# A rebuilt two-block gated attention kernel on eight cores: fp32 probabilities multiplied in 32-column products, key blocks and mask chain in another order, identity matrices made on GpSimd, small early transfers

## The chip, the cores and the metric

The kernel runs on all 8 cores of one Trainium2 chip. No core talks to another: each takes one half (256 tokens) of one of the four sequences and the whole context of that sequence. The metric is the device time of the slowest core, in microseconds (us); the median of three runs is compared.

## The reference

Four residual blocks follow each other. Per core x has 256 rows of 128 numbers, the context 154 rows, the mask 256 x 154.

```python
x = x + tanh(g_xattn[0]) * L0_xattn(layernorm(x), ctx, mask)   # 16 heads of 8, softmax over 154 keys, then @ Wu + bu
x = x + tanh(g_ffn[0])   * L0_ffn(layernorm(x))                # 8 experts 128 -> 256 -> 128, silu, top 2 of softmax
x = x + tanh(g_xattn[1]) * L1_xattn(layernorm(x), ctx)         # one head, K_hat = cos(K @ Wr + br), softmax, @ V
x = x + tanh(g_ffn[1])   * L1_ffn(layernorm(x))                # bf16 -> e4m3 -> 128x128 product -> bf16 + bias
```

## The kernel before

The 256 rows are two tiles of 128 tokens, s = 0 and 1. Every engine has its own program, and the order within it is written out by hand in the table ORDER (lines 282 to 307): a step is written `name:tile:part`, and engines wait for each other only by semaphores. So a step stands behind everything ahead of it in the list of its engine.

**Start.** SP issues nine loads (lines 317 to 325), ACT two (554, 555: context with the key weights, and the query and value weights). The identity matrix comes with a transfer of its own (`consts`, line 319). DVE spreads the weights into `wk_x` and `wq_x` (603), PE makes keys (838), ACT and DVE split them into an f16 high part and the rest (457, 628), and DVE copies four blocks into the block-diagonal `kdiag` (635). POOL computes the inverse deviation (356) and the mask bias (380, 381) after the tensor that waits for `consts` (340).

**First attention.** Per tile there are four head groups g. Step `row` (PE, 897 and 898) makes the scores of all 154 keys with queries on the partitions: two products of q with keys, two of the identity with the bias, all with 128 rows and 308 columns. DVE takes the maximum (675), PE turns it (`max`, 913), DVE adds it to the query stack (683). Step `sc` (PE, 931 and 937) makes the scores again with keys on the partitions, in five units u: four for the first 128 keys of four heads each, the fifth for the remaining 26 keys of all heads, stacked as 104 rows. ACT takes the exponential twice per unit, once in fp32 and once in f16 (506, 507); POOL or DVE subtract to a low f16 part (`lo`, 427 or 670); step `av` (PE, 956) uses each probability block of 128 x 128 as the weights and the 17 columns of values, ones and low values as the moving operand: four heads times two parts, eight f16 products a unit. Its output has queries on the partitions, so after division (711, 713) it is turned on PE (`att_t`, 968) and copied on ACT (511) before the projection (`proj`, 975).

**Experts.** x1 is normalised (578 to 588), turned (988), split into f16 parts (526, 731). `up` takes 12 f16 products (1011 to 1013) a group of four, and its weights are split by ACT (478, 480) and POOL (441). `down` takes four fp32 products a pair of experts (1029); DVE adds them (761). Each fp32 product stands in the profile as two instructions.

**Second attention and FP8 layer** (the tail): x2 is turned (1037), multiplied (1044), exponential (545), turned (1050), times v1 (1057), added (795), normalised to bf16 (588), turned (1063), rounded to e4m3 on DVE (808, 594 to 598), multiplied (1069; 1071 adds what lies beyond the range of e4m3), and scaled, biased and stored (815 to 817, 328). Between them stand `warm` steps: zero products of 512 columns (1078) that keep the array occupied.

Of the kernel before, what the change touches and what calls it, by code (L numbers as in the profile page):

```python
# [9 lines left out]
P = 128  # L10
# [15 lines left out]
VC = 2 * DK + 1  # L26
# [14 lines left out]
def columns(parts):  # L41
    at, cols = 0, {}
    for name, n in parts:
# [7 lines left out]
CTX_COLS, CTX_N = columns([("wk1", P), ("wr1", P), ("wv1", P), ("bv1", P), ("bk1", 1), ("br1", 1)])  # L51
REST_COLS, REST_N = columns([("wu0", P), ("bu0", P), ("wq1_t", P), ("bq1", 1), ("wg", E_N), ("g", 4), ("s", 2)])


CONST_COLS, CONST_N = columns([("ident", P), ("iota", E_N), ("one", 1), ("k_part", 1), ("q_part", 1),
                               ("own_head", HG)])


def flamingo_half(nc, x, ctx_wk, mask, w_first, w_ctx, w_rest, w1, w2, kern, kbias, consts, out):
    S, D = x.shape  # L60
    T = ctx_wk.shape[1] - P
    ST = S // P
    T0 = P
    TR = T - T0
    RB = HG * TR
    TH = T // 2
    UNITS = NG + 1
    assert D == P and ST == 2 and RB <= P and T % 2 == 0

    x_v = x.rearrange("(s p) d -> p s d", p=P)  # L70
    out_v = out.rearrange("(s p) d -> p s d", p=P)
    mask_v = mask.rearrange("(s p) t -> p s t", p=P)

    with ExitStack() as stack:
# [13 lines left out]

        first_sb = sb("first_sb", [P, FIRST_N], F32)
        ctxw_sb = sb("ctxw_sb", [P, CTX_N], F32)  # L90
        rest_sb = sb("rest_sb", [P, REST_N], F32)
        c_sb = sb("c_sb", [P, CONST_N], F32)
# [10 lines left out]
        kern_sb = sb("kern_sb", [P, P], BF16)  # L103
        kbias_sb = sb("kbias_sb", [P, P], BF16)
# [3 lines left out]
        half_gate = sb("half_gate", [P, 2], F32)  # L108
# [6 lines left out]

        ctx_wk_sb = sb("ctx_wk_sb", [P, T + P], F32)
        ctx_sb, wk0 = ctx_wk_sb[:, 0:T], ctx_wk_sb[:, T:T + P]
        ctx_rest = sb("ctx_rest", [P, HG, TR], F32)
# [3 lines left out]
        krest = sb("krest", [P, NG, HG, TR], F16)  # L122
        v_all = sb("v_all", [P, P], F32)
        vaug = sb("vaug", [P, H, VC], F16)
        v_rest = sb("v_rest", [P, P], F32)
        v_own = sb("v_own", [P, NG, HG, DK], F32)
        vrest = sb("vrest", [P, NG, HG, VC], F16)
# [9 lines left out]
        wq_stats = sb("wq_stats", [P, 6], F32)  # L137
        wq_mv = sb("wq_mv", [P, 2], F32)
        wq_c = sb("wq_c", [P, P], F32)
        bq_khat = sb("bq_khat", [P, T], F32)  # L140
        bq_rows = sb("bq_rows", [P, P], F32)
        v1_raw = sb("v1_raw", [P, 2, D], F32)
        v1 = sb("v1", [P, 2, D], F32)


        x_sb = sb("x_sb", [P, ST, D], F32)
        x_bu = sb("x_bu", [P, ST, D], F32)
        mask_sb = sb("mask_sb", [P, ST, T], I32)
        kept = sb("kept", [P, ST, T], BF16)
# [3 lines left out]
        bias_rest = sb("bias_rest", [P, ST, HG, TR], BF16)  # L153
# [24 lines left out]
        top_f = sb("top_f", [P, ST, 2], F32)  # L178
# [3 lines left out]
        pick = sb("pick", [P, ST, 2, E_N], F32)  # L182
        wx = sb("wx", [P, ST, E_N], F32)
# [7 lines left out]
        r1g = sb("r1g", [P, ST], F32)  # L191
# [5 lines left out]
        fv, fc, fw, fo = (sb(n, [P, ST + 1, P], F32) for n in ("fv", "fc", "fw", "fo"))  # L197
        over = sb("over", [P, ST + 1, P], BF16)
# [11 lines left out]
        ident = cst("ident")  # L210
# [10 lines left out]
        TURNB = (2, 3)  # L221
# [37 lines left out]
        dve_step, pool_step, bias_ready, rest_bias_ready, score_mm, probs_ready = sems(
            "dve_step pool_step bias_ready rest_bias_ready score_mm probs_ready")  # L260
        probs_lo_ready = [[sem(f"probs_lo_ready_{s}_{u}") for u in range(UNITS)] for s in range(ST)]
# [3 lines left out]
         att_ready, att_tr, att_t_ready, y0_mm) = tile_sems(  # L265
# [9 lines left out]
        def listed(text):  # L275
# [25 lines left out]
                up:0:3 gate:1 up:1 up:1:1 x2_t up:1:2 wqk up:1:3 s1 p1_t x2_t:1 s1:1 p1_t:1  # L301
# [855 lines left out]
```

## Time and profile before

| | us |
|---|---|
| median of three runs | 70.12 (70.11 to 70.91) |
| profiled execution: span of the slowest core | 68.2 |
| spans of the eight cores | 65.9 to 68.2 |
| busy in that span: PE / DVE / ACT / POOL | 50.1 / 50.4 / 30.8 / 30.4 |

The profile is one execution, shown for the slowest core, core 2. PE is TensorE's products and PEld its weight loads, DVE is VectorE, ACT is ScalarE, POOL is GpSimd, SP issues transfers. Busy time of PE overlaps itself, since products are pipelined: what a product costs in a stream is the distance between the starts of two neighbours, not its own duration. PEclk is TensorE's granted clock as a share of 2.4 GHz.

### The profile page before, as it was taken

To read this page: it belongs to the slowest core of one execution; us is meant where nothing else is said; L and a number is where in the kernel's file an instruction comes from. 1 tells how busy PE (TensorE), PEld (TensorE's weight loads), DVE (VectorE), ACT (ScalarE), POOL (GpSimd) and SP (SyncE) were. 2 spreads that over 40 slices of the span, in tenths; PEclk is the share of its full clock that TensorE was granted. 3 is DMA by queue.
4 is the path that set the end of the run, shared out by engine and by line. 5 is a ranking of instruction groups with operands and counts; after the bars stand their busy time and mean duration, and the time that the engine had idled before them with its cause. 6 is when DMAs were issued, how large, how long until landed. Compare 5 with 4: busy or idle time off the path is not lost.

```text
span 68.2 us, 1269 instructions; the slowest of 8 cores (65.9 to 68.2 us)
## 1 busy us (share of the span) xinstructions
PE 50.1 (73%) x436; PEld 38.1 (56%) x436; DVE 50.4 (74%) x154; ACT 30.8 (45%) x70; POOL 30.4 (45%) x53
## 2 busy tenths in 40 slices
PE   5958297777992778850399999999999844997020
PEld 2308196435561657610379999999999623560000
DVE  3559599788899989998875559167778687747850
ACT  0800437796999095960084970460984013200000
POOL 6001896990996999274995081000020032503500
PEclk9999999999999999999555599988888875555555
DMA  0998999920000000000000000000000000000101
GB/s 0 220 157 210 261 304 355 334 74 0 0 10 0 0 5 0 5 10 0 0 0 0 0 0 0 0 0 10 0 0 0 0 0 0 0 0 0 38 0 38
DMA packets 2133, 3.47 MB, mean 51 GB/s; under 512 B 464, under 2 KB 1744, under 8 KB 1872
## 3 DMA queue, kind: packets, MB, share of 16 engines
q1 hardware_dynamic: 1840, 3.12, 16.4%
q10 hardware_dynamic: 288, 0.28, 1.7%
q8 instruction: 3, 0.05, 0.3%
q14 instruction: 2, 0.02, 0.1%
HBM read 3.27 MB, written 0.13 MB: 50 GB/s over the span
## 4 chain that ended last, share of the span: by engine, by line
PE 38%; DVE 33%; DMA 13%; issue 4%; SPq 3%; ACT 3%; POOL 1%
DMA w_sb<-w 13%; PE ps L1029 12%; DVE neg_max L675 4%; DVE probs_lo L670 4%; PE ps L1011 4%; PE ps L1013 3%; PE ps L1012 3%; PE ps L1078 2%; PE ps L956 2%; DVE stats L578 2%; DVE x_bu L690 2%; DVE xn L588 2%; DVE kern_r L598 2%; PE ps L968 2%; POOL rstd L356 1%
## 5 line engine op out<-in xcount | busy, mean ns | idle before, releaser
L356 POOL TENSOR_TENSOR rstd<-var_e,half_neg 128x1 f32<-128x1 f32 (+1 forms) x7 | 4.4, 634 | 17.5 <-DVE var_e L584 17.5
L1029 PE MATMUL ps<-w_sb,h_sb 128*128 128x128 f32 x64 | 9.2, 298 | 0.0
L1078 PE MATMUL ps<-const-float32-0.0 128*128 128x512 bf16 x20 | 8.6, 581 | 0.8 <-PEq L1149 0.8
L1029 PEld LDWEIGHTS ps<-w_sb,h_sb 128*128 128x128 f32 x64 | 8.6, 212 | 0.0
L427 POOL TENSOR_TENSOR probs_lo<-probs,probs_hi 128x512 f16<-128x512 f32 (+1 forms) x5 | 5.9, 1195 | 3.7 <-ACT probs_hi L507 3.7
L1013 PE MATMUL ps<-xn_hi,w_lo 128*128 128x128 f16 x32 | 7.3, 253 | 0.0
L1012 PE MATMUL ps<-xn_lo,w_hi 128*128 128x128 f16 x32 | 7.3, 252 | 0.0
L1011 PE MATMUL ps<-xn_hi,w_hi 128*128 128x128 f16 x32 | 7.2, 250 | 0.0
L506 ACT ACTIVATE probs<-ps 128x512 f32<-128x512 f32 (+1 forms) x10 | 6.0, 604 | 2.5 <-PE ps L937 2.5
L675 DVE TENSOR_REDUCE neg_max<-ps 128x4 f16<-128x616 f32 x8 | 6.2, 801 | 0.7 <-PE ps L898 0.6
L761 DVE SCALAR_TENSOR_TENSOR acc<-ps,wx,acc 128x128 f32<-128x128 f32 x14 | 4.9, 350 | 1.6 <-PE ps L1029 1.3
L507 ACT ACTIVATE probs_hi<-ps 128x512 f16<-128x512 f32 (+1 forms) x10 | 6.1, 608 | 0.0
L441 POOL TENSOR_TENSOR w_lo<-w_s,w_hi 128x512 f16<-128x512 f32 x4 | 4.6, 1156 | 2.7 <-ACT w_s L480 2.7
L897 PE MATMUL ps<-kdiag,qst 128*128 128x308 f16 x16 | 4.4, 294 | 0.8 <-DVE qst L662 0.4
L536 ACT ACTIVATE h_sb<-ps 128x512 f32<-128x512 f32 x8 | 4.7, 596 | 0.1
L1078 PEld LDWEIGHTS ps<-const-float32-0.0 128*128 128x128 bf16 x20 | 2.5, 134 | 3.5 <-issue 3.2
L898 PE MATMUL ps<-bias_st,identb 128*128 128x308 bf16 x16 | 4.4, 293 | 0.0
L670 DVE TENSOR_TENSOR probs_lo<-probs,probs_hi 128x512 f16<-128x512 f32 (+1 forms) x5 | 4.1, 825 | 0.0
L956 PE MATMUL ps<-vaug,probs_hi 128*128 128x17 f16 x32 | 2.4, 172 | 2.3 <-DVE probs_lo L670 2.3
L1011 PEld LDWEIGHTS ps<-xn_hi,w_hi 128*128 128x128 f16 x32 | 3.7, 116 | 0.1
L931 PE MATMUL ps<-identb,bias_st 128*128 128x512 bf16 x8 | 3.1, 382 | 0.9 <-DVE qst L683 0.8
L1012 PEld LDWEIGHTS ps<-xn_lo,w_hi 128*128 128x128 f16 x32 | 3.7, 114 | 0.2
(186 smaller groups left out, 131.9 us busy)
## 6 DMA issues: line engine op xcount, KB each, us to landing
w_sb<-w SPq DMA_DIRECT2D x2, 1024.0 KB, 10.3
ctxw_sb<-w_ctx SPq DMA_DIRECT2D x1, 257.0 KB, 5.3
rest_sb<-w_rest SPq DMA_DIRECT2D x1, 199.5 KB, 6.4
mask_sb<-mask SPq DMA_DIRECT2D x1, 154.0 KB, 3.7
ctx_wk_sb<-ctx_wk ACTq DMA_DIRECT2D x1, 141.0 KB, 3.0
x_sb<-x SPq DMA_DIRECT2D x1, 128.0 KB, 3.2
first_sb<-w_first ACTq DMA_DIRECT2D x1, 128.0 KB, 3.6
out<-x SPq DMA_DIRECT2D x2, 64.0 KB, 1.6
```

What stands on the lines that cost most here:

```text
L356: nc.gpsimd.tensor_tensor(rstd[:, n, t], var_e[:, n, t], half_neg[:, t], ALU.pow).then_inc(rstd_ready[s], 1)
L427: nc.gpsimd.tensor_tensor(probs_lo[0:rows, s, u, :], probs[0:rows, s, u, :], probs_hi[0:rows, s, u, :], ALU.subtract).then_inc(probs_lo_re ...
L506: nc.scalar.activation(probs[0:rows, s, u, :], src, ACT.Exp)
L507: nc.scalar.activation(probs_hi[0:rows, s, u, :], src, ACT.Exp).then_inc(probs_ready, 1)
L670: nc.vector.tensor_tensor(probs_lo[0:rows, s, u, :], probs[0:rows, s, u, :], probs_hi[0:rows, s, u, :], ALU.subtract).then_inc(probs_lo_re ...
L675: nc.vector.tensor_reduce(neg_max[:, s, g, :].rearrange("p (j r) -> p j r", r=ROWS)[:, :, MROW], quarters(ROWB + 2 * (g % 2)), X, ALU.max, ...
L761: nc.vector.scalar_tensor_tensor(out=acc[:, s, e % 2, :], in0=ps[:, DOWNB[v % 2], D * (e % 2):D * (e % 2) + D], scalar=wx[:, s, e:e + 1], ...
L1011: nc.tensor.matmul(o, w1_hi[:, f, :], xn_hi[:, s, :], start=True, stop=False)
L1012: nc.tensor.matmul(o, w1_hi[:, f, :], xn_lo[:, s, :], start=False, stop=False)
L1013: last = nc.tensor.matmul(o, w1_lo[:, f, :], xn_hi[:, s, :], start=False, stop=True)
L1029: last = nc.tensor.matmul(ps[:, DOWNB[v % 2], D * (e % 2):D * (e % 2) + D], h_sb[:, s, 2 * e + c, :], w2_sb[:, 2 * e + c, :], start=(c == ...
L1078: nc.tensor.matmul(bank(idle), zero.broadcast_to([P, P]), zero.broadcast_to([P, 4 * P]), start=True, stop=True)
```

## The change

The whole kernel is rewritten in its details. What bears on time:

- **Values times probabilities.** ACT takes one exponential a unit, in fp32; there is no f16 copy, no low part and no `lo` step. `av` now has the values as weights (128 rows, 32 columns, fp32) and the probabilities as the moving operand (128 x 128, fp32). A unit has eight such products: one for the values and one for the sums, for each of four heads, and head j writes PSUM partitions 32j to 32j+31. Columns that aren't needed are zero. The output already has features on the partitions, so `att_t` and its copy go, and the projection follows the division.
- **Row scores.** The two query-key products have 64 rows each (partitions 0 to 63 and 64 to 127) in place of 128; the two bias products stay.
- **Fifth unit of scores.** 16 products of 128 columns, each writing 26 partitions, in place of four.
- **Start.** `consts` travels with the context; x and the mask are laid out on the host so that each partition is one run of bytes; two transfers fewer. POOL makes a matrix of column minus row and compares it with zero to get the identity. ACT spreads the weights, makes the f16 and bf16 identities, copies one of the four key blocks; DVE has three. The mask is used as it came: DVE takes one maximum over it, POOL compares and multiplies. The fifth unit's key copy is gone.
- **Elsewhere.** `x_bu` goes from DVE to POOL, the centred weights from DVE to a PE product (`cen`) copied by ACT. The second block's values (`v1`) are multiplied after the last exponential, with the gate folded in. In the tail the overflow product becomes a scale per row made on POOL, the gate step after the reciprocal is gone, and the `warm` steps stand elsewhere: 20 products before, 28 after.

```diff
 "tensor": listed("""
-    warm:7:8 kx vx xn0_t kc xn0_t:1 v1 q q:0:1 q:1 z row row:0:1 row:0:2 max row:0:3 sc sc:0:1
-    max:0:1 row:1 sc:0:2 sc:0:3 av row:1:1 sc:0:4 row:1:2 max:1 row:1:3 av:0:1 sc:1 av:0:2 av:0:3
-    sc:1:1 av:0:4 max:1:1 att_t sc:1:2 sc:1:3 av:1 proj sc:1:4 av:1:1 warm:7:4 av:1:2 av:1:3 xn1_t
-    av:1:4 up gate att_t:1 up:0:1 proj:1 up:0:2 down down:0:1 up:0:3 xn1_t:1 down:0:2 up:1 gate:1
-    up:1:1 down:0:3 wqk up:1:2 x2_t up:1:3 down:1 s1 down:1:1 down:1:2 p1_t down:1:3 o1 x2_t:1 s1:1
-    xq warm:7:1 p1_t:1 warm:7:3 o1:1 y1 warm:7:4 xq:1 y1:1
+    warm:7:9 kx xn0_t vx xn0_t:1 q q:0:1 q:1 row kc row:0:1 z cen max row:0:2 row:0:3 sc sc:0:1 row:1
+    av max:0:1 row:1:1 row:1:2 sc:0:2 av:0:1 row:1:3 max:1 sc:0:3 sc:0:4 av:0:2 av:0:3 av:0:4 sc:1
+    sc:1:1 max:1:1 proj av:1 sc:1:2 sc:1:3 av:1:1 sc:1:4 xn1_t av:1:2 av:1:3 av:1:4 up up:0:1 wqk
+    proj:1 gate v1 up:0:2 down up:0:3 xn1_t:1 down:0:1 gate:1 up:1 down:0:2 down:0:3 up:1:1 up:1:2
+    x2_t down:1 s1 up:1:3 down:1:1 down:1:2 down:1:3 p1_t o1 x2_t:1 warm:7:2 s1:1 warm:7:3 xq p1_t:1
+    warm:7:2 o1:1 y1 warm:7:3 warm:7:4 xq:1 warm:7:5 y1:1
 "vector": listed("""
-    norm0 kx vx mask wq xn0 xn0_t k_rows k_dve:0:1 k_dve:0:3 k_dve k_dve:0:2 q q:0:1 row row:0:1 q:1
-    max row:0:2 row:0:3 max:0:1 row:1 x_bu row:1:1 lo:0:3 max:1 row:1:2 scales row:1:3 attn max:1:1
-    lo:1 wq_c lo:1:1 w_fp8 proj norm1 lo:1:2 xn1 lo:1:4 xn1_t attn:1 gate pick proj:1 norm1:1 down
+    norm0 mask rq xn0 xn0:1 k_rows k_dve k_dve:0:1 q k_dve:0:2 vr q:0:1 row row:0:1 q:1 max row:0:2
+    scales row:0:3 row:1 max:0:1 row:1:1 max:1 row:1:2 row:1:3 attn max:1:1 proj norm1 xn1 xn1_t
+    w_fp8 attn:1 proj:1 norm1:1 gate xn1:1 pick xn1_t:1 down down:0:1 down:0:2 gate:1 down:0:3 pick:1
...
 "scalar": listed("""
-    kx xn0_t:1 q kc q:0:1 vblocks w_up z x_bu q:1 w_up:0:1 sc sc:0:1 sc:0:2 sc:0:3 sc:0:4 w_up:0:2
-    sc:1 sc:1:1 att_t sc:1:2 sc:1:3 sc:1:4 xn1_t khat gate att_t:1 up w_up:0:3 up:0:1 up:0:2 xn1_t:1
+    wk wq idents kx xn0_t xn0_t:1 vhi q k_act:0:3 q:0:1 q:1 kc gates z cen sc sc:0:1 w_up w_up:0:1
+    sc:0:2 sc:0:3 sc:0:4 w_up:0:2 sc:1 sc:1:1 sc:1:2 sc:1:3 xn1_t sc:1:4 khat w_up:0:3 up up:0:1 wqk
...
 "gpsimd": listed("""
-    norm0 bias bias:1 w_gate bias_r k_rest vblocks w_up lo lo:0:1 lo:0:2 lo:0:4 zred lo:1:3 norm1
-    w_up:0:1 w_fp8 w_up:0:2 w_up:0:3 norm1:1 norm2 norm2:1 norm3 xq norm3:1 xq:1
+    ident norm0 centre bias x_bu sums bias:1 bias_r zred w_lo w_lo:0:1 w_lo:0:2 norm1 w_gate w_fp8
+    w_lo:0:3 norm1:1 norm2 v1 norm2:1 norm3 xq norm3:1 xq:1
...
+            nc.gpsimd.iota(diag[:, :], [[1, P]], base=0, channel_multiplier=-1).then_inc(diag_set, 1)
...
+                nc.gpsimd.tensor_scalar(ident[:, :], diag[:, :], 0.0, 1.0, ALU.is_equal, ALU.mult).then_inc(ident_set, 1)
...
+            def residual(*_):
+                pool.wait_ge(gates_set, 1)
+                settled(nc.gpsimd.tensor_scalar(g_bu[:, :], w_r("bu0"), gates[:, 0:1], None, ALU.mult))
+                nc.gpsimd.tensor_tensor(x_bu[:, :, :], x_sb[:, :, :], g_bu[:, :].unsqueeze(1).broadcast_to([P, ST, D]),
...
-                nc.scalar.activation(probs[0:rows, s, u, :], src, ACT.Exp)
-                nc.scalar.activation(probs_hi[0:rows, s, u, :], src, ACT.Exp).then_inc(probs_ready, 1)
+                nc.scalar.activation(probs[:, s, u, :], bank(SCB + n % 2), ACT.Exp).then_inc(probs_ready, 1)
...
                 for i in range(2):
-                    nc.tensor.matmul(o, qst[:, s, g, :], kdiag[:, g, 2 * i:2 * i + 2, :], start=True, stop=False)
+                    r = slice(half * i, half * i + half)
+                    nc.tensor.matmul(o[:, 2 * i:2 * i + 2, :], qst[r, s, g, :], kdiag[r, g, 2 * i:2 * i + 2, :],
+                                     start=True, stop=False)
...
+                        for g in range(NG):
+                            last = nc.tensor.matmul(o[ROWS * g:ROWS * g + TR, P * j:P * j + P], kdiag[:, g, j, T0:T],
+                                                    qst[:, s, g, :], start=False, stop=(j == HG - 1),
...
-                    for part in (probs_hi, probs_lo):
-                        last = nc.tensor.matmul(o[:, at], part[0:rows, s, u, P * a:P * a + P], v,
+                for part in range(2):
+                    for j in range(HG):
+                        r = slice(ROWS * j, ROWS * j + ROWS)
+                        at = P * u + ROWS * j
+                        if u < NG:
+                            v = v_col[:, at:at + ROWS] if part == 0 else one_col[:, ROWS * u:ROWS * u + ROWS]
+                        else:
+                            v = vrest_col[:, j, :] if part == 0 else onerest_col[:, :]
+                        last = nc.tensor.matmul(o[r, P * part:P * part + P], v, probs[:, s, u, P * j:P * j + P],
...
-                nc.tensor.matmul(ps[:, L1B[s], P:2 * P], xq_t[:, s, :], kern_q[:, :], start=True, stop=False)
-                pe.wait_ge(over_ready[s], 1)
-                nc.tensor.matmul(ps[:, L1B[s], P:2 * P], over[:, s, :], kern_q[:, :], start=False, stop=True
+                nc.tensor.matmul(ps[:, L1B[s], P:2 * P], xq_t[:, s, :], kern_q[:, :], start=True, stop=True
```

## Rows read from the trace of the kernel before

**Rows 1.** Busy time in four stretches of core 2 (us; x instructions), PEclk: granted clock

```profile
core 2: us, PE busy (x) PEld busy (x) DVE busy (x) ACT busy (x) POOL busy (x), PEclk, DMA share, GB/s
...
15.30:35.10 19.80, 13.03 (x164) 8.96 (x165) 17.81 (x39) 12.26 (x26) 14.12 (x18) 0.93 0.01 2
35.10:40.00 4.90, 4.90 (x47) 4.83 (x47) 3.04 (x16) 3.79 (x9) 2.08 (x4) 0.59 0.00 0
40.00:53.70 13.70, 13.70 (x140) 13.61 (x140) 9.13 (x38) 6.36 (x15) 1.81 (x3) 0.86 0.01 1
53.70:68.20 14.50, 7.26 (x27) 3.75 (x25) 9.47 (x35) 1.17 (x4) 3.39 (x7) 0.55 0.03 9
```

**Rows 2.** Chain that ended last, first attention: start us, us, what

```profile
17.07 0.13 PE ps L897
...
23.17 0.39 PE ps L931
23.56 0.22 PE ps L937 x4
23.78 0.39 PE ps L956 x16
...
29.48 1.12 DVE kern_r L598
...
33.83 0.61 DVE probs_lo L670
```

**Rows 3.** Timeline of the start: start us, us, engine, line, operation

```profile
4.84 0.17 DVE L584 TENSOR_SCALAR var_e<-mv 128x2 f32<-128x2 f32 x1
4.92 0.36 DVE L603 TENSOR_SCALAR wk_x<-ctx_wk_sb 128x384 f32<-128x384 f32 x1
...
6.55 0.30 POOL L340 CAST vrest<-c_sb 128x16 f16<-128x16 f32 x1 [4.71 <-DMA c_sb<-consts]
...
6.86 0.71 POOL L356 TENSOR_TENSOR rstd<-var_e,half_neg 128x2 f32<-128x2 f32 x1
...
9.24 1.95 PE L860 MATMUL ps<-xn_t,wq_x 128*128 128x128 f32 x16
...
9.72 1.55 DVE L635 COPY kdiag<-k_st 32x616 f16<-32x616 f16 x4
...
12.58 1.51 DVE L675 TENSOR_REDUCE neg_max<-ps 128x4 f16<-128x616 f32 x2 [0.40 <-PE ps L898]
...
13.64 0.19 ACT L472 ACTIVATE gates<-rest_sb 128x4 f32<-128x4 f32 x1
...
15.36 0.39 PE L931 MATMUL ps<-identb,bias_st 128*128 128x512 bf16 x1 [0.40 <-DVE qst L683]
```

**Rows 4.** Groups by form: count | busy us, mean ns | idle before

```profile
L675 DVE TENSOR_REDUCE neg_max<-ps 128x4 f16<-128x616 f32 x8 | 6.2, 801 | 0.7 <-PE ps L898 0.6
L761 DVE SCALAR_TENSOR_TENSOR acc<-ps,wx,acc 128x128 f32<-128x128 f32 x14 | 4.9, 350 | 1.6 <-PE ps L1029 1.3
...
L670 DVE TENSOR_TENSOR probs_lo<-probs,probs_hi 128x512 f16<-128x512 f32 x4 | 3.4, 862 | 0.0
...
L690 DVE SCALAR_TENSOR_TENSOR x_bu<-rest_sb,gates,x_sb 128x128 f32<-128x128 f32 x2 | 2.4, 1243 | 0.0
L956 PE MATMUL ps<-vaug,probs_hi 128*128 128x17 f16 x32 | 2.4, 172 | 2.3 <-DVE probs_lo L670 2.3
...
L398 POOL TENSOR_SCALAR z_arg<-z_k 128x154 f32<-128x154 f32 x1 | 1.1, 1052 | 0.0
```

**Rows 5.** Chain that ended last, experts and tail: start us, us, what

```profile
36.60 1.06 PE ps L968 x4
...
40.04 1.84 PE ps L1029 x16
...
58.32 1.28 PE ps L1078 x3
...
65.14 0.12 PE ps L1071
```

More of the change, by code:

```diff
@@ L50, with flamingo_half @@
 FIRST_COLS, FIRST_N = columns([("wq0", P), ("wv0", P)])
[L51 to L62, printed above, removed]
+CTX_COLS, CTX_N = columns([("wk1", P), ("wr1", P), ("wv1", P), ("bk1", 1), ("br1", 1)])
+REST_COLS, REST_N = columns([("wu0", P), ("bu0", P), ("wq1", P), ("bq1", 1), ("wg", E_N), ("g", 4), ("s", 2), ("bv1", P)])
+CONST_COLS, CONST_N = columns([("iota", E_N), ("one", 1), ("k_part", 1), ("q_part", 1), ("own_group", NG)])
+def flamingo_half(nc, x, ctx_wk, mask, w_first, w_ctx, w_rest, w1, w2, kern, out):
+    D = P
+    ST = x.shape[1] // D
+    T = ctx_wk.shape[1] - P - CONST_N
     T0 = P
     TR = T - T0
-    RB = HG * TR
     TH = T // 2
     UNITS = NG + 1
-    assert D == P and ST == 2 and RB <= P and T % 2 == 0
-    x_v = x.rearrange("(s p) d -> p s d", p=P)
+    assert ST == 2 and TR <= ROWS and T % 2 == 0
     out_v = out.rearrange("(s p) d -> p s d", p=P)
-    mask_v = mask.rearrange("(s p) t -> p s t", p=P)
     with ExitStack() as stack:
@@ L470, in gate_values, with second_values @@
+            def second_values(*_):
+                act.wait_ge(v1_mm, 1)
+                act.wait_ge(gates_set, 1)
+                nc.scalar.activation(v1[0:TH, :, :],
+                                     ps[0:TH, VB, 2 * P:2 * P + 2 * D].rearrange("p (c d) -> p c d", d=D), ACT.Copy,
+                                     scale=gates[0:TH, 2:3]).then_inc(v1_copied, 1)
             def gate_values(*_):
@@ new lines, in weighted_v @@
+                o = av_place(s)
+                for part in range(2):
+                    for j in range(HG):
+                        r = slice(ROWS * j, ROWS * j + ROWS)
+                        at = P * u + ROWS * j
+                        if u < NG:
+                            v = v_col[:, at:at + ROWS] if part == 0 else one_col[:, ROWS * u:ROWS * u + ROWS]
+                        else:
+                            v = vrest_col[:, j, :] if part == 0 else onerest_col[:, :]
+                        last = nc.tensor.matmul(o[r, P * part:P * part + P], v, probs[:, s, u, P * j:P * j + P],
+                                                start=(u == 0 and part == 0), stop=(u == NG and part == 1),
@@ L961, in weighted_v @@
                     last.then_inc(av_mm[s], 1)
-            def turn_att(s, _):
-                pe.wait_ge(max_done[ST - 1], NG)
-                pe.wait_ge(att_ready[s], 2)
-                for part in range(2):
-                    last = nc.tensor.matmul(turn_place(s, 0), att[:, s, part, :], ident, start=(part == 0),
-                                            stop=(part == 1))
-                last.then_inc(att_tr[s], 1)
             def project(s, _):
```

496 lines of the change are left out of this document (242 added, 254 removed).

## The prediction

> **What bounds the kernel now.** I read the busy times by stretch first, then the chain that ended last, then the timeline of the start, then the groups by form. In the first attention, 15.3 to 35.1, DVE is busy 17.8 of 19.8 us and PE only 13.0, although PE's figure counts overlaps [rows 1]. The chain says the same: from 25.2 to 34.4 it hardly leaves DVE, and its last link is a low part, 0.61, that the last value products wait for [rows 2]. Because PE waits there, its clock is low afterwards: 0.59 of 2.4 GHz in the first 4.9 us of the experts, where PE is busy all the time [rows 1]. From 40.0 to 53.7 PE is the bound with a clock of 0.86. From 53.7 on nothing is full; it is a chain of small DVE steps with PE at 0.55 [rows 1]. So the attention is worth DVE time, the experts PE time and clock, the tail latency.
>
> **The start.** The first inverse deviation could begin at 5.0, when its variance is there, but POOL stands until 6.85 behind the tensor that waits for `consts` [rows 3]. Without that transfer the power (0.71) ends at 5.7 in place of 7.6. The rest of that chain is as before, and ends later than it might since ACT now has the key copy and the copy of xn0 in one queue; I take query products at 7.2 against 9.24, 2.0 earlier. Key weights on ACT are as early as on DVE (4.92). One of four key blocks, 0.37 each (1.55 for four), leaves DVE. The first maximum moves from 12.58 to about 10.4, and `sc` from 15.36 to 13.2, since what lies between is the same but for q:1: **-2.15**. Bounds: POOL's iota and comparison are shown by no row; between 0 and 1.05 each, the longest POOL operation of such a size [rows 4]. At 1.05 each behind four more fills the identity is ready near 5.5, just before its use, so 0 to 0.8 is at stake, and I take 0.2 of it as already in my 7.2. The term is -1.3 to -2.6.
> A new wait: POOL's `x_bu` stands behind the gates, made from the rest of the weights, and `bias:1` and the fifth unit's bias stand behind `x_bu`. The gates were made at 13.6 only because ACT had other work [rows 3]. They now come ahead of the weight splits, near 11.6; with two sums and two bias steps POOL is through by about 14, when `row:1` wants its bias. I cost it at 0; if ACT is late by 1 us, `row:1` is too, and as much is lost.
>
> **DVE in the attention.** Gone are the two `x_bu` (2.4), DVE's five low parts (four of them 3.4) [rows 4], the centred weights and one of three steps of each division. Those x_bu show a second price: 1.24 for a step whose like takes 0.35 [rows 4], while POOL worked. Eight maxima of 0.80 stay, 6.4 [rows 4]. With shifts and the query part DVE has about 8.3 us from the first maximum to the last, so by 19 to 20 it is through if PE keeps up. DVE is no longer the bound. ACT was busy 12.3 of 19.8 us [rows 1] and now takes one exponential where it took two, so it isn't either. PE is.
> The Trainium skill (SBUF — State Buffer, "SBUF: two separate sides") says that a DVE operation with two SBUF inputs and a GpSimd one exclude each other; the trace agrees with 1.24 against 0.35. By it the DVE steps left there, which read PSUM, keep their price; the sum already has them so.
>
> **PE in the attention.** Prices of a stream at the full clock: 308 columns 0.13, four times 128 columns 0.22, 16 value products 0.39, so 0.20 a unit [rows 2]; an fp32 instruction of 128 columns 1.84 / 16 = 0.115, two to a product, 0.23 [rows 5].
> New value unit: eight fp32 products. No row shows products that fill only 32 columns. Above: each takes its full time, 8 x 0.23 = 1.84. Below: four heads at once, 2 x 0.23 = 0.46. I take the middle one: products are issued in order, and the second instruction of a head must wait for its first on the same columns, so only neighbouring heads overlap, one instruction time a product: 8 x 0.115 = 0.92, and 0.03 for the change of shape, 0.95. Ten units: 9.5, against 2.0 before.
> Row scores: before 4 x 0.13 = 0.53; the two with 64 rows together 0.40, one after the other 0.53; six units in this stretch, 2.4 to 3.2, taken 2.4. Fifth unit of scores: 0.22 for the bias and 16 x 0.055 = 0.9 alone, 0.2 together; I take 1.1, twice. Four-head units 0.44, eight of them, 3.5. Three turns 0.3, projection and turn of xn1 0.35. Sum 9.5 + 2.4 + 2.2 + 3.5 + 0.65 = 18.3.
> Laid out by the new order from 13.2, with `row:1` to `row:1:3` held a little by DVE's maxima while value units fill in: the fourth unit of tile 0 goes near 21, tile 0's division near 22.5, tile 1's units 22.5 to 30.5. That is 17.3 from `sc` to `up`, about a microsecond under the sum because two row steps are done ahead. Before it was 35.1 - 15.35 = 19.8: **-2.5**. Tile 0's chain of norm and turn (about 4 us) lies beside tile 1's units. If the low bound holds the term is -6; with the high one it is +7.4.
>
> **Experts.** 35.1 to 53.7. At full clock PE's work is 4.9 x 0.59 + 13.7 x 0.86 = 14.7 us [rows 1]. Less the turn of tile 1's attention, 1.06 at half clock, 0.5 [rows 5]; more the second values, four instructions, 0.45: 14.6. PE no longer idles ahead of it, so I take the clock of the busy stretch, 0.86, throughout: 17.0 against 18.55, **-1.5**. At 0.81 it is 18.0, at 1.0 14.6.
>
> **Tail.** The overflow product, 0.12, goes [rows 5]; the row scale on POOL, three small steps, lies beside DVE's five steps of rounding. Three `warm` steps held the products with v1 for 1.28 [rows 5]; there are two now, but more elsewhere (seven, then five) that may hold the last turn and product. A better clock shortens fp32 turns. I take **-0.4**, between -1.5 and +1.
>
> **The sum.** 68.2 - 2.15 - 2.5 - 1.5 - 0.4 = 61.65. The median of the runs, 70.12, lies 1.9 over the profiled span; with the same on top: **63.6 us**.
>
> **Rivals.** (1) All four heads run at once: a unit 0.5, 4 us less in the attention, of which DVE's chain and the waits keep 0.8: 60.4. For it: nothing in the data of one head touches another's columns. Against: the order of issue. Chance 0.22.
> (2) Changing the shape of the array costs. A value product of 17 columns takes 172 ns from end to end while its successors start every 25 [rows 2, 4]; if each change between full, 64-row and 32-column products empties the array, 0.15 is laid bare, and some 28 changes from `sc` on make 4.2, of which I have 0.3 plus slack: 67.0. Chance 0.14. The Trainium skill (TensorEngine Tiling (Array Packing), "Key Properties") says that changing the tiling mode drains TensorE and that tiles operate in parallel; no row of the kernel before can show either.
> (3) The other side: 32-column products don't overlap. A unit 1.84, ten units 8.9 us more than my 9.5: up at 39.5 or later, 72.5; with changes of shape 74. It decides from a unit of 0.95 + 6.5 / 10 = 1.6 upward. For it: weights and data of a full-size fp32 product never overlap with the next one's here. Chance 0.17.
> (4) The change does little: start and attention are freed, but POOL's wait for the gates, or ACT's queue with the weight splits between `sc:0:1` and `sc:0:2`, holds tile 1 by 4 us or more: 69.5. Against: ACT stood idle 7.5 of 19.8 us even with two exponentials a unit [rows 1], and PE has a value unit and rows to fill such a hole. Chance 0.05.
>
> **How the numbers follow.** My forecast has 0.42, rival 1 0.22, 2 0.14, 3 0.17, 4 0.05. The range must hold 0.8: from rival 1 with a good clock, 59.5, to rival 2 with the late start, 69.0; it leaves out rival 3 and the edges. The forecast's own range is 61.5 to 66. A difference of 2%, 1.4 us, is about what a measurement can tell from none. Faster by over 2% (under 68.7): forecast, rivals 1 and 2, less a little: 0.77. Slower: rival 3, 0.16. Within: 0.07.
>
> **What would show it.** In the profile after: POOL's first power near 5, first maximum near 10.4. The distance between starts of neighbouring value products of one unit: 0.115 an instruction pair is my step, 0.05 is rival 1, 0.23 rival 3; a gap of 0.15 at each change of shape is rival 2. DVE's idle time in the attention should be named after PE. `up` near 30.5, its clock over 0.8 from the first product. Wrong above all if the value products are serial, or if PE waits on another engine in the middle of the attention.

## The result and the profile after

The changed kernel takes **58.53 us** (median of six runs, 58.25 to 59.04) against 69.89 for the kernel before beside it: ratio **0.845** (0.839 to 0.851). The direction was forecast; 63.6 us and the range from 59.5 were too high. A second sample, taken with the experiments, gave 59.07 us, ratio 0.843 (0.8375 to 0.848).

In some executions the cores of one half of the chip show a lower clock and take longer, so of e11 and e12 below only cores 4 to 7 are read and of e4, in the comparisons of stages, only cores 0 to 3; these three and e2 have no interval and stand with their medians.

The stages, as means over the eight cores of one profiled execution each, in us. The marks are the start of the first maximum, the first `sc` product, the first `up` product, the end of the last `acc` step and the end of the issue of the last store. The prediction ended the experts at 53.7, 0.7 us ahead of the last `acc` on core 2 (54.39), so its last two forecasts match these stages only roughly.

| | first max | `sc` | `sc` to `up` | `up` to last `acc` | tail | end |
|---|---|---|---|---|---|---|
| before | 12.64 | 15.30 | 19.73 | 18.43 | 11.56 | 65.02 |
| after | 10.71 | 13.89 | 14.16 | 16.13 | 10.64 | 54.82 |
| difference | -1.93 | -1.41 | -5.57 | -2.30 | -0.92 | -10.20 |
| forecast | -2.2 | -2.15 | -2.5 | -1.5 | -0.4 | -6.55 |

The slowest span went from 68.2 to 56.8, 1.2 more than the means, because the slowest core before lay 1.6 behind the mean and the slowest one after only 0.4. Half of the gain, and 3.1 of the 3.65 us by which the stages were missed, are in the attention.

Busy time by stretch of the kernel after, core 4 (the slowest): attention, start of the experts, rest of them, tail. It answers to [rows 1].

```profile
core 4: us, PE busy (x) PEld busy (x) DVE busy (x) ACT busy (x) POOL busy (x), PEclk, DMA share, GB/s
14.20:28.40 14.20, 13.80 (x261) 8.81 (x259) 8.87 (x23) 9.49 (x18) 9.74 (x19) 1.00 0.01 2
28.40:33.30 4.90, 4.90 (x69) 4.74 (x66) 3.80 (x15) 4.29 (x12) 2.37 (x4) 1.00 0.02 5
33.30:44.20 10.90, 10.65 (x121) 10.09 (x118) 8.31 (x34) 5.75 (x13) 1.88 (x3) 1.00 0.01 3
44.20:56.80 12.60, 7.39 (x36) 3.51 (x36) 9.18 (x36) 1.37 (x5) 3.03 (x9) 0.90 0.03 10
```

DVE fell from 17.8 of 19.8 us to 8.9 of 14.2, PE is the bound with 13.8 of 14.2, and the granted clock, 0.59 at the start of the experts before, is 1.00 throughout them.

The chain that ended last, attention of the kernel after, core 4 (start us, us, what):

```profile
15.29 0.24 PE ps L899 x2
15.53 0.37 PE ps L902 x2
15.90 0.57 PE ps L968 x16
16.47 0.22 PE ps L918 x2
...
20.29 0.34 PE ps L945 x16
20.62 1.39 PE ps L968 x48
22.04 0.97 DVE inv_sum L694
23.03 0.30 DVE att_t L695
...
26.72 0.26 PE ps L991
26.98 1.50 PE ps L968 x48
```

Where [rows 2] go from DVE step to DVE step, this chain hardly leaves PE. Value products are L968: 48 instructions in 1.39 us are three units, **0.46 a unit** of 16, where I had 0.95. A unit that stands alone between products of another shape takes 0.57, and a row unit (L899 and L902) 0.61.

The start, in the timeline of the kernel after, core 4; the rows answer to [rows 3].

```profile
4.56 2.23 PE L828 MATMUL ps<-ctx_wk_sb,wk_x 128*128 128x154 f32 x8
...
4.85 0.72 POOL L353 TENSOR_TENSOR rstd<-var_e,half_neg 128x2 f32<-128x2 f32 x1 [1.24 <-DVE var_e L610]
...
5.65 0.20 DVE L656 SCALAR_TENSOR_TENSOR rstd_q<-any_kept,rstd 128x2 f32<-128x2 f32 x1
...
6.89 0.77 ACT L450 ACTIVATE k_hi<-ps,ctx_wk_sb 128x616 f16<-128x616 f32 x1 [0.59 <-PE ps L828]
...
7.70 0.85 DVE L629 SCALAR_TENSOR_TENSOR k_st<-k_hi,ctx_wk_sb,ps 128x616 f16<-128x616 f16 x1 [1.20 <-ACT k_hi L450]
...
10.36 0.31 PE L899 MATMUL ps<-kdiag,qst 64*128 64x308 f16 x2 [0.35 <-DVE kdiag L644]
...
11.07 1.67 DVE L675 TENSOR_REDUCE neg_max<-ps 128x4 f16<-128x616 f32 x2 [0.26 <-PE ps L902]
...
11.97 0.61 POOL L366 TENSOR_SCALAR g_bu<-rest_sb,gates 128x128 f32<-128x128 f32 x1 [4.49 <-ACT gates L497]
...
12.93 0.27 PE L918 MATMUL ps<-ident,neg_max 128*128 128x128 f16 x2 [0.35 <-ACT z_k L530]
...
14.25 0.38 PE L936 MATMUL ps<-identb,bias_st 128*128 128x512 bf16 x1
```

The power comes at 4.85, as forecast, and ends at 5.57, 2.0 ahead of [rows 3]. But the first row of scores waits for `kdiag`, the end of the key chain: keys, `k_hi`, `k_st`, four block copies. On this core the eight key products took 2.23 us, against 1.31 in the kernel before's slowest core; on core 7 of the same execution they took 1.57, with a granted clock of 1.00 on both cores, and the first maximum came at 10.40. POOL waited 4.49 us for the gates, which cost nothing visible: `bias:1` began at 13.60 and its row units ran in the stream.

### The profile page after: what moved, and what is told of

Its sections match the earlier page's. It is cut to its first block, busy times and chain, and to the rows that moved or that the text cites. A ratio compares the mean times of both kernels' runs of the same rounds, so it can differ in the third digit from the quotient of the medians.

```text
span 56.8 us, 1466 instructions; the slowest of 8 cores (55.9 to 56.8 us)
## 1 busy us (share of the span) xinstructions
PE 49.2 (87%) x546; PEld 34.9 (61%) x546; DVE 39.7 (70%) x128; ACT 28.5 (50%) x65; POOL 24.6 (43%) x54
## 4 chain that ended last, share of the span: by engine, by line
PE 69%; DVE 19%; issue 3%; ACT 2%; POOL 1%; DVEq 0%; ACTq 0%
PE ps L1032 13%; PE ps L968 9%; PE ps L1080 8%; PE ps L902 5%; PE ps L828 4%; PE ps L899 3%; PE ps L1014 3%; PE ps L936 3%; PE ps L1016 3%; PE ps L1015 3%; PE ps L941 2%; DVE inv_sum L694 2%; DVE kdiag L644 2%; DVE stats L604 2%; DVE k_st L629 2%
## 5 line engine op out<-in xcount | busy, mean ns | idle before, releaser
L353 POOL TENSOR_TENSOR rstd<-var_e,half_neg 128x1 f32<-128x1 f32 (+1 forms) x7 | 4.1, 583 | 16.3 <-DVE var_e L610 16.3
L536 ACT ACTIVATE probs<-ps 128x512 f32<-128x512 f32 x10 | 5.6, 596 | 5.1 <-PE ps L941 5.1
L1032 PEld LDWEIGHTS ps<-w_sb,h_sb 128*128 128x128 f32 x64 | 7.6, 192 | 0.2 <-issue 0.2
L1014 PE MATMUL ps<-xn_hi,w_hi 128*128 128x128 f16 x32 | 5.7, 219 | 0.0
L1016 PE MATMUL ps<-xn_hi,w_lo 128*128 128x128 f16 x32 | 5.7, 219 | 0.0
L1015 PE MATMUL ps<-xn_lo,w_hi 128*128 128x128 f16 x32 | 5.7, 219 | 0.0
L902 PE MATMUL ps<-bias_st,identb 128*128 128x308 bf16 x16 | 3.5, 299 | 0.0
L968 PE MATMUL ps<-probs,v_col 128*32 128x128 f32 x64 | 3.3, 280 | 0.0
L968 PE MATMUL ps<-probs,one_col 128*32 128x128 f32 x64 | 3.2, 273 | 0.0
L1016 PEld LDWEIGHTS ps<-xn_hi,w_lo 128*128 128x128 f16 x32 | 3.1, 98 | 0.0
L941 PE MATMUL ps<-qst,kdiag 128*128 128x128 f16 x32 | 3.1, 219 | 0.0
L941 PEld LDWEIGHTS ps<-qst,kdiag 128*128 128x128 f16 x32 | 2.5, 98 | 1.0
```

Source lines behind the costliest of these rows:

```text
L536: nc.scalar.activation(probs[:, s, u, :], bank(SCB + n % 2), ACT.Exp).then_inc(probs_ready, 1)
L902: last = nc.tensor.matmul(o[:, 2 * i:2 * i + 2, :], identb[:, :], bias_st[:, s, :].unsqueeze(1).broadcast_to([P, 2, T]), start=False, stop ...
L941: last = nc.tensor.matmul(o[:, P * j:P * j + P], kdiag[:, u, j, 0:T0], qst[:, s, u, :], start=False, stop=(j == HG - 1), skip_group_check= ...
L968: last = nc.tensor.matmul(o[r, P * part:P * part + P], v, probs[:, s, u, P * j:P * j + P], start=(u == 0 and part == 0), stop=(u == NG and ...
L1014: nc.tensor.matmul(o, w1_hi[:, f, :], xn_hi[:, s, :], start=True, stop=False)
L1015: nc.tensor.matmul(o, w1_hi[:, f, :], xn_lo[:, s, :], start=False, stop=False)
```

## The experiments

**The kernel after again, and its row scores at 128 rows.** The first is a second sample; the second undoes the 64-row products.

```diff
-nc.tensor.matmul(o[:, 2 * i:2 * i + 2, :], qst[r, s, g, :], kdiag[r, g, 2 * i:2 * i + 2, :], ...
+nc.tensor.matmul(o[:, 2 * i:2 * i + 2, :], qst[:, s, g, :], kdiag[:, g, 2 * i:2 * i + 2, :], ...
```

> The changed kernel once more, as the partner of the three others on the same chip. All theories: 58.5 us, within 0.5.

> The changed kernel with the query-key products of the row scores taken back to 128 rows. The changed kernel's trace shows 0.60 to 0.61 us of PE a row unit (0.24 to the bias products, 0.37 to the next step) where 0.53 stood before. Theory A (each change of shape empties the array, about 0.11, and a row unit pays it twice to save one product of 0.13): the unit falls to 0.53, its bias pair from 0.37 to 0.26, and the time by 0.3 to 0.6 us. Theory B (the two 64-row products only follow each other, and there is no price for the change): the query-key pair 0.26, the bias pair still 0.37, the time up by 0.1 to 0.2 us.

Measured: 59.07 us, and 59.08 with 128 rows (ratios 0.843, and 0.845 with 0.832 to 0.857). From `sc` to `up` it is 13.94 instead of 14.16 on every core, and a row unit takes 0.53 again; the 0.2 us don't show in the medians. By the distances between starts on core 4, the 64-row pair ran together (0.24 for both, against 0.26), but what stands ahead of it lost more: a bias pair takes 0.37 when a 64-row pair follows and 0.26 when a 128-row pair does. So the pair saves 0.02, and the change of shape into it costs 0.1. Behind a 64-row pair and ahead of a full-size product (17.46 us) the bias pair takes 0.28.

**Order of issue inside a value unit.** The loops over heads and over values/sums change places.

```diff
-for part in range(2):
-    for j in range(HG):
+for j in range(HG):
+    for part in range(2):
```

> The changed kernel with the loops of the value products swapped: for each head values and then sums, so that neighbours now share their 32 columns. Theory A (my step of the prediction, order of issue binds: a product that shares columns with the one ahead waits for it): a value unit grows from 0.46 to between 0.8 and 0.95, the time by 2.5 to 4.5 us. Theory B (a product waits only for its own columns and later ones pass): the unit stays at 0.46, the time within 0.3.

Measured: 59.45 us; the profiled execution took 59.06. `sc` to `up` is 14.31, +0.15. The timeline of core 4 shows two units behind the fifth unit of scores (the names of the groups do not follow the new order; the distances do):

```profile
20.29 0.41 PE L945 MATMUL ps<-qst,kdiag 128*26 128x128 f16 x16
20.52 0.44 PE L968 MATMUL ps<-probs,v_col 128*32 128x128 f32 x8
20.74 0.44 PE L968 MATMUL ps<-probs,one_col 128*32 128x128 f32 x8
20.96 0.46 PE L968 MATMUL ps<-probs,v_col 128*32 128x128 f32 x8
```

Eight instructions still take 0.22. My step let a product overlap only with its neighbour in the queue; then the order of the sixteen would have shown in ten units. It shows as 0.015 a unit. The order of issue does not bind.

One reading is left: a product of 32 columns might simply take a quarter of the time, one after the other. The starts in the trace of the kernel after speak against it. The value products under way at 20.55 us, core 4:

```profile
20.45 0.28 PE L968 MATMUL ps<-probs,v_col 128*32 128x128 f32 x4
```

Each of these four, one for each head, lasts 0.27 us, and together they last 0.28: their starts are 3 ns apart. The next four start 0.109 us after them, which is what one full-size fp32 instruction takes in a stream (0.11, below). In this run, head by head, each head's own instructions start 0.109 apart too.

**All value products over 128 columns.** Weights of 128 columns instead of 32, each product writing all partitions, the weights of the sums filled with ones; attention's values and sums are then mixtures of heads, so this run's time stands for an array that is never shared.

```diff
-v = v_col[:, at:at + ROWS] if part == 0 else one_col[:, ROWS * u:ROWS * u + ROWS]
+v = v_col[:, P * u:P * u + P] if part == 0 else one_col[:, 0:P]
...
-last = nc.tensor.matmul(o[r, P * part:P * part + P], v, ...
+last = nc.tensor.matmul(o[:, P * part:P * part + P], v, ...
```

> The kernel after, with every product of the value step made 128 columns wide instead of 32, so each takes the whole array and no two can run at once. The instructions, their number and their order stay; attention's values and sums come out as mixtures of heads, so the output is not the reference's. Theory A, four 32-column products run at once: a unit of 16 instructions goes from 0.45 to 16 x 0.115 = 1.84 us, ten of them add 13.9, and with the engine at 87% busy nearly all of it shows: span 68 to 71, sc to up 26 to 28. Theory B, the products were already one after another and the 0.45 comes of something else (short 128-column moving rows): under 2 us more.

Measured: **71.06 us**, ratio 1.025 (1.020 to 1.031); `sc` to `up` 26.75 against 14.16. The timeline of core 4:

```profile
15.52 1.05 PE L968 MATMUL ps<-probs,v_col 128*128 128x128 f32 x8
16.40 1.06 PE L968 MATMUL ps<-probs,one_col 128*128 128x128 f32 x8
17.30 0.28 PE L918 MATMUL ps<-ident,neg_max 128*128 128x128 f16 x2
```

The same 16 instructions take 1.78 us instead of 0.46, four times as long, 0.11 each. This is rival 3 built by hand (72.5 by my sum). With the starts above it shows that in the changed kernel four heads share the array at a time.

**The kernel before without its low parts.** One exponential a unit, f16 probabilities only, value products as before with half their number, no `lo` step on VectorE or GpSimd; the output lacks the low part.

```diff
-                nc.scalar.activation(probs[0:rows, s, u, :], src, ACT.Exp)
...
-                    for part in (probs_hi, probs_lo):
+                    for part in (probs_hi,):
...
-                norm0 bias bias:1 w_gate bias_r k_rest vblocks w_up lo lo:0:1 lo:0:2 lo:0:4 zred lo:1:3 norm1
+                norm0 bias bias:1 w_gate bias_r k_rest vblocks w_up zred norm1
```

> The kernel before without the low parts of the probabilities: one exponential a unit, in f16, no subtraction on POOL and DVE, four value products a unit in place of eight. It leaves out what the low part adds to the precision. Theory A (DVE, and the low parts above all, bound the first attention): the first product of the experts starts 4 to 6 us earlier, near 30, with PE's idle stretch of 30 to 35 gone, the clock in the first 5 us of the experts rises from 0.59 to over 0.8, and the time falls by 5 to 8 us. Theory B (the value products' order and the start set the attention): the time falls by under 2.5 us.

Measured: **62.94 us** (62.4 to 63.34) against 69.26 (68.96 to 70.44) beside it. `sc` to `up` is 14.23. So leaving out the low part alone, with the old products, old start and old tail, brings 6.3 of the 11.4 us. Yet the bound is another one. Busy time from `sc` to `up` on core 0 of this run, columns as above:

```profile
15.30:29.40 14.10, 10.79 (x123) 7.63 (x125) 11.14 (x34) 7.68 (x15) 7.00 (x14) 1.00 0.01 2
```

One group of the same stretch (count | busy us, mean ns | idle before):

```profile
L689 DVE SCALAR_TENSOR_TENSOR x_bu<-rest_sb,gates,x_sb 128x128 f32<-128x128 f32 x2 | 0.6, 345 | 0.0
```

PE is at 10.8, DVE at 11.1, and the chain that ended last lies on DVE from 20.3 to 26.4, then on POOL's power and DVE's norm, 1.18. So without the low part DVE, not PE, is still what `up` waits for. In the changed kernel DVE has 8.9 and PE 13.8. Both come to 14.2 by different ways. And `x_bu`, 1243 ns in [rows 4], takes 345 here, though POOL is busy beside it too: on this core with a step of one input (`z_part`, 18.04 to 18.64, over `x_bu` from 18.21 to 18.56). On core 4 of this run the second `x_bu` takes 622 beside a step of two inputs (`z_red`, 18.52 to 19.04), and in the kernel before both lie beside `probs_lo`, also of two inputs; each of these three ends about 0.14 behind POOL's step. So DVE's step waited for POOL's steps of two inputs and hardly for those of one; the prediction's sentence on SBUF has any GpSimd operation, and here the traces differ from it.

**The clock of the experts.** The kernel before with nine more unused products in the idle time ahead of `up`.

```diff
-warm:7:4 av:1:2 av:1:3 xn1_t
+warm:7:8 av:1:2 av:1:3 warm:7:5 xn1_t
```

> The kernel before with nine more zero products of 512 columns in PE's idle stretch between 30 and 34 (four more, then five). Theory A (the clock lost in that idle stretch costs the experts time): granted clock in 35 to 40 from 0.59 to over 0.85, the experts 1.2 to 2 us shorter, the time 1 to 2 us lower. Theory B (the low clock of the experts has another cause, such as the load of the neighbours, or the zero products delay the units): within 0.6.

Measured: 68.94 us, ratio 0.993 (0.988 to 0.998). The stage from `up` to the last `acc` fell on all cores to 16.6 to 16.8, mean 16.74 against 18.43. Core 2 of the kernel before, then of this one, 35 to 40 us:

```profile
35.00:40.00 5.00, 5.00 (x49) 4.86 (x47) 3.04 (x16) 3.89 (x9) 2.18 (x4) 0.59 0.00 0
```

```profile
35.00:40.00 5.00, 4.76 (x59) 4.38 (x57) 4.16 (x20) 3.96 (x10) 2.90 (x5) 1.00 0.00 0
```

The clock goes from 0.59 to 1.00 and 1.7 us come back in that stage; the mean span falls from 66.6 to 65.3, but only 0.1 to 0.8 reach the time (by the interval), which goes by the slowest core. In this execution two cores started late, with `sc` at 16.3 and 17.1, and these two have the longest spans (66.6 and 66.5). Whether that is chance I did not test.

**The clock of the tail, from both sides.** The kernel after without its 19 unused products of the tail, and the kernel before with the changed kernel's.

```diff
-o1 x2_t:1 warm:7:2 s1:1 warm:7:3 xq p1_t:1
-warm:7:2 o1:1 y1 warm:7:3 warm:7:4 xq:1 warm:7:5 y1:1
+o1 x2_t:1 s1:1 xq p1_t:1 o1:1 y1 xq:1 y1:1
```

> The changed kernel without its 19 zero products in the tail. Theory A (they hold the clock and pay for their place): granted clock in the tail from 0.91 or more to about 0.6, fp32 turns and products there about twice as long, the time up by 0.5 to 1.5 us. Theory B (they mostly stand in the way of the last turn and product): the time falls by 0.3 to 0.8 us.

```diff
-o1 x2_t:1 s1:1 xq warm:7:1 p1_t:1 warm:7:3 o1:1 y1 warm:7:4 xq:1 y1:1
+o1 x2_t:1 warm:7:2 s1:1 warm:7:3 xq p1_t:1 warm:7:2 o1:1 y1 warm:7:7 xq:1 warm:7:5 y1:1
```

> The kernel before, with the changed kernel's unused products in the gaps of its tail. Theory A, the tail is shorter in the changed kernel because the granted clock stays up there: the tail goes from 12.2 to about 11, the rows at 55 to 65 show a granted clock of 0.8 or more, the time is 0.8 to 1.2 us less. Theory B, the tail's gain has another cause: within 0.3 us of before.

Measured without them: 59.5 us, ratio 0.8585 (0.853 to 0.864) against 0.843 and 0.845 with them, so they are worth about 1 us (0.4 to 1.5 by the intervals). The tail is 11.2 to 11.5 on five cores and 10.7 on the other three. Core 2, tail 11.48, then the same core of the kernel after, tail 10.64:

```profile
45.00:50.00 5.00, 2.88 (x12) 1.69 (x10) 3.81 (x16) 1.17 (x4) 1.83 (x5) 0.68 0.00 0
50.00:55.00 5.00, 0.62 (x3) 0.21 (x2) 4.05 (x16) 0.00 (x0) 1.27 (x4) 0.50 0.00 0
```

```profile
45.00:50.00 5.00, 4.29 (x23) 2.08 (x21) 4.48 (x18) 1.18 (x4) 1.78 (x5) 1.00 0.00 0
50.00:55.00 5.00, 2.45 (x12) 0.77 (x9) 3.82 (x15) 0.00 (x0) 1.26 (x4) 1.00 0.04 13
```

Put into the kernel before, the same products give 69.25 us, ratio 0.997 (0.993 to 1.001): my expectation of 0.8 to 1.2 missed. Its tail is 11.26 in the mean, 0.3 less. I had taken core 2's tail of 12.2 for all, but in the kernel before it is 11.0 to 11.1 on four cores and 11.7 to 12.3 on four. With the products it is 10.97 to 10.99 on six cores and 12.1 on two, cores 1 and 4, and the time goes by the slowest core. Core 0 (tail 10.99), then core 4 (tail 12.12):

```profile
59.00:62.00 3.00, 3.00 (x13) 1.03 (x11) 2.42 (x11) 0.00 (x0) 1.08 (x3) 0.81 0.07 22
```

```profile
58.00:61.00 3.00, 3.00 (x10) 1.14 (x9) 1.43 (x7) 0.00 (x0) 0.56 (x1) 0.52 0.07 22
```

On core 0 the granted clock stood at 0.81 through the whole tail, on core 7 at 1.00 up to the last product, and the tails are the same (10.99 and 10.97). So 0.81 costs the tail nothing, and a stretch near 0.50 cost 1.1 us here. The products alone do not rule out such a stretch in this kernel. Experts at 1.00 ahead of them are not enough either: core 4 had those. Why two cores fell and none of the changed kernel's did stays open.

**Both together.** The kernel before without low parts and with those products in the tail.

> The kernel before without the low parts and the first exponential (as in e4_no_low_part), and with the changed kernel's unused products in the tail (as in e10_tail_warm). Theory A, up to the end of the kernel the rest of the gain is TensorE's granted clock in the tail: up to end goes from e4's 28.5 us on core 0 to the changed kernel's 26.8, the time from 62.9 to 61.2 to 61.9, and what is left against the changed kernel, 2.5 to 3 us, is its start (1.3) and steps of its tail. Theory B, the products in the tail bring no more than they did on the kernel before: within 0.4 of 62.9.

Measured: 63.86 us on a chip where the kernel before took 71.09. On cores 4 to 7 the tail is 10.97 on each, against 11.68 in the mean of e4's cores 0 to 3; `up` to the end is 27.97 against 28.37. So there 0.7 us of the tail do appear, though not the 26.8 to the end that my first theory had: two of the four cores ran their experts at a clock of 0.90 (17.66 us), and the changed kernel's tail is 10.64. The time itself can't be compared.

**What held the start.** Three edits: the copy that waits for `consts` moved behind the first power; the identity made on POOL as well, so that nobody ahead of the norm waits for `consts`; and, on the kernel after, weight spread and identity casts put back on DVE.

```diff
-norm0 bias bias:1 w_gate
+norm0 own bias bias:1 w_gate
```

> The kernel before with the copy that waits for the transfer of consts moved behind the first inverse deviation on POOL; nothing else. Theory A (that wait held the whole query chain): first power at 5.0 in place of 6.9, first maximum 0.5 to 1.2 us earlier (the turn of xn0 still needs the identity, which lands near 6.5), the time 0.4 to 1.2 lower. Theory B (key chain and DVE's queue set the first maximum anyway): first power at 5.0 and the first maximum within 0.3.

```diff
-norm0 bias bias:1 w_gate
+ident norm0 own bias bias:1 w_gate
```

> The kernel before, with the changed kernel's identity (iota and compare on GpSimd) and the copy out of the constants' transfer moved behind the norm, so that neither the first power nor the identity casts nor the first transposes wait for that transfer. Theory A, the constants' transfer holds the start: query products 0.5 to 1.2 us ahead of 9.24, the time 0.4 to 1.2 less. Theory B, VectorE's own list (kept mask, query weight, identity casts, all ahead of the query norm) holds it: the first maximum stays within 0.3 us of 12.58 and the time within 0.3.

```diff
 "vector":
-norm0 mask rq xn0 xn0:1 k_rows
+norm0 mask wq idents rq xn0 xn0:1 k_rows
 "scalar":
-wk wq idents kx xn0_t
+wk kx xn0_t
```

> The kernel after, with the spread of the query weight and the two identity copies put back on VectorE, behind the mask and ahead of the query norm, as in the kernel before; the identity still comes from GpSimd. Theory A, these steps on VectorE hold the start (in the kernel before, the query norm waited for them although the first power was early): three more steps of 0.35 to 0.5 us, first query product and first maximum 0.7 to 1.3 us later than 7.6 and 10.7, the time 0.7 to 1.3 more than the kernel after. Theory B, the keys and their copies gate the first row: the first maximum within 0.3 us.

Measured: 69.49 us, ratio 1.001 (0.997 to 1.005), for the first; 68.91, 0.995 (0.992 to 0.998), for the second; for the third the first maximum comes at 10.89 on cores 4 to 7, against 10.79. The power did begin early, at 5.13 and 5.14 in the mean, 1.7 earlier, and the first maximum moved by 0.2 and 0.3. That is a mean over two kinds of core. Core 6, then core 7 in the second kernel:

```profile
5.13 1.31 PE L847 MATMUL ps<-ctx_wk_sb,wk_x 128*128 128x154 f32 x8 [0.79 <-DVE wk_x L612]
...
11.41 1.51 DVE L684 TENSOR_REDUCE neg_max<-ps 128x4 f16<-128x616 f32 x2 [0.40 <-PE ps L907]
```

```profile
5.25 0.96 POOL L360 TENSOR_TENSOR rstd<-var_e,half_neg 128x2 f32<-128x2 f32 x1 [2.36 <-DVE var_e L593]
...
5.50 2.42 PE L847 MATMUL ps<-ctx_wk_sb,wk_x 128*128 128x154 f32 x8 [1.16 <-DVE wk_x L612]
...
5.85 0.32 DVE L650 TENSOR_SCALAR kept<-mask_sb 128x308 bf16<-128x308 int32 x1 [0.29 <-DMA mask_sb<-mask]
...
6.21 0.47 DVE L651 TENSOR_REDUCE any_kept<-kept 128x2 f32<-128x308 bf16 x1
...
7.14 0.15 DVE L656 TENSOR_TENSOR rstd_q<-rstd,any_kept 128x2 f32<-128x2 f32 x1
...
8.02 0.77 ACT L466 ACTIVATE k_hi<-ps,c_sb 128x616 f16<-128x616 f32 x1 [4.86 <-PE ps L847]
...
12.87 0.81 DVE L684 TENSOR_REDUCE neg_max<-ps 128x4 f16<-128x616 f32 x1 [0.40 <-PE ps L907]
```

The eight key products take 1.31 or 2.42 us, at the same granted clock of 1.00, and the first maximum follows:

| | keys in 1.31: cores, first maximum | keys in 2.42: cores, first maximum |
|---|---|---|
| before | 7, 12.57 | 1, 13.17 |
| power first (e6) | 3, 12.18 | 5, 12.62 |
| identity on POOL (e8) | 3, 11.62 | 5, 12.82 |

So where the keys ran fast, the early power brought 0.4 us and the early power and identity together 0.95: the wait for `consts` did hold the start, as the first theory said, and the slow keys on five of eight cores hid most of it. At `sc` 0.4 of the 0.95 are left on the fast cores (14.77 against 15.20). Whether the edits make slow keys more frequent or that is chance stays open. On core 7 the power ends at 6.2, but DVE reaches the query norm at 7.14 only: it waits for the mask, then spreads and casts. And keys that ended at 7.9 put `k_hi` at 8.02, on which the first row stands. The third kernel says that the spread and the casts on DVE cost the changed kernel little, 0.1 us. What remains between 11.62 and the kernel after's 10.71 is that wait for the mask and the key chain itself, started 0.7 us earlier in the mean because the spread runs on ACT the moment the weights land. I did not try these two apart.

**The copy of xn0 off ACT.** On the kernel after, with rows at 128: DVE copies tile 0's transposed norm.

```diff
 "vector":
-norm0 mask rq xn0 xn0:1 k_rows
+norm0 mask rq xn0 xn0:1 xn0_t k_rows
 "scalar":
-wk wq idents kx xn0_t xn0_t:1 vhi
+wk wq idents kx xn0_t:1 vhi
```

> The kernel after, with the copy of the first tile's transposed norm on VectorE instead of behind the key copy on ScalarE, and the row scores' products back at 128 rows. Theory A, the copy behind the key copy holds the query products: they start 0.3 to 0.6 us earlier, and first maximum and end follow, 0.3 to 0.7 us less than the kernel after. Theory B, VectorE's key diagonals, which now come after the copy, gate the first score row: within 0.2 us of the kernel after.

Measured: 58.37 us, ratio 0.843 (0.839 to 0.848), level with the kernel after. Query products 0.1 us earlier, first maximum no earlier (10.83 against 10.71): key diagonals on DVE gate the first row, as the second theory said.

## Why the prediction was wrong, step by step

**Right.** That DVE bounded the attention, that in the changed kernel PE would, and that the experts would gain by the clock. The chain and the windows show the first two, e5 the third. The power at 5 (4.85) and no loss by POOL's wait for the gates are right too.

**The step that failed: the value unit at 0.95 us.** I reasoned that products are issued in order and that only neighbouring heads overlap. The runs show 0.46: my lower bound, rival 1. Undoing the sharing costs 12.6 us (e3b) and another order of issue 0.15 (e2). Ten units at 0.49 less is 4.9 us, and the attention was forecast 3.1 too long. The Trainium skill (TensorEngine Tiling (Array Packing), "Key Properties") has tiles operate in parallel; the trace agrees with 0.46 against 1.78. I had read the rule and given it to a rival with 0.22.

**Two smaller terms in that sum.** The fifth unit of scores takes 0.22 + 0.34 = 0.56, not 1.1. A row unit takes 0.61 where another follows, not 0.40: the 64-row products run together, but the changes of shape around them lay about 0.1 bare each. That is the mechanism of rival 2, which had 0.15 for each of 28 changes. Four row units follow `sc`, not six; 4 x 0.61 came to the 2.4 of my sum by luck. With measured prices: 10 x 0.46 + 4 x 0.61 + 2 x 0.56 + 8 x 0.44 + 0.8 for turns and the projection = 12.5, and by estimate a dozen more changes at 0.11, 1.3, gives 13.8, against 14.16. PE also stood for about 0.5 us ahead of tile 0's projection, waiting for the division on DVE, which ended at 23.33. A slip in the sum's bounds: with the high bound the term was given as +7.4, but 8.9 on top of -2.5 is +6.4.

**Start, -2.15 forecast, -1.41 measured.** To the first maximum it was nearly right (-1.93), though by another chain than the one I followed: not the query norm but the keys end last. Between it and `sc` I took the time as unchanged. It grew by 0.5, since `max` now waits for the copy of z (12.80 on core 4) and two row units, `row:0:2` and `row:0:3`, stand between it and `sc` where one stood before.

**Experts, -1.5 forecast, -2.3 measured.** I held the clock at 0.86; it was 1.00. My way to the work at full clock was off as well: clock times time gave 14.7 us for the kernel before, 15.2 up to the last `acc` on core 2 (0.79 x 19.29), but at a clock of 1.00 (e5) that stage needs 16.7. What PE spends waiting for DVE and ACT does not shrink with its clock; that this is the whole difference is my reading, no run separates it. The changed kernel takes 16.1.

**Tail, -0.4 forecast, -0.92 measured.** e7 shows that the unused products hold the clock and are worth about 1 us. With them gone the changed kernel's tail, 11.16, is still 0.4 under the 11.56 of before.

**Where the 11.4 us are.** Before to e4: 6.3, the low part. e4 to after, on the means of cores 0 to 3, 57.76 to 54.74: start 1.4, `sc` to `up` 0.0, experts 0.6, tail 1.0. The other 2 us lie between these means and the slowest core's time (1.4) and between the chips (the kernel before took 69.26 beside e4 and 69.89 beside the changed kernel).

## What to carry to other kernels

Four products that each fill a quarter of the array's columns and write different partitions run in the time of one. That makes fp32 instead of split f16 affordable: a value unit costs TensorE 0.46 us instead of 0.20, and the splitting leaves the slower engines, which were the bound. Keep products of one shape together, and price every change. Before costing a start by its most visible wait, follow every input of the first product that needs all of them. And look at every core: a gain on some can be hidden by a stage that ran slowly on others.

## What the runs showed of the hardware that I had not expected

- Four fp32 products with 32 columns each run at once whatever the order in which they are issued: starts 3 ns apart, 16 instructions in 0.46 us, against 1.78 with 128 columns.
- A change between products of full size and of 64 rows or 32 columns lays about 0.1 us bare at a clock of 1.00 (0.37 against 0.26 for the bias pair; 0.57 against 0.46 for a value unit).
- A granted clock of 0.81 cost the tail nothing, 0.50 did: 10.99 us at 0.81 throughout (e10, core 0), 10.97 at 1.00 (core 7), 12.12 with 0.52 in three of its microseconds (core 4).
- A two-input step of DVE waited for POOL's two-input steps (1243 ns beside `probs_lo`, 622 beside `z_red`) and not for a one-input step (345 beside `z_part`).
- The eight key products took 1.57 us on one core and 2.23 on another of one execution of the kernel after, 1.31 and 2.42 in e8. The granted clock reads 1.00 there on all of them, so it does not tell why. Their starts are 0.131 or 0.256 us apart, and on cores 2, 6 and 7 of the kernel after the distance changes from the one to the other between two products. In e8 this moved the first maximum by 1.2 us, more than any single edit to the start did.
